# The prologue of a gated delta-rule layer: gates inside the first q/k stage, norms by Ln and Exp, and another order of loads

**Profile.** The page is one execution under the profiler, slowest core; times in us unless marked ns, Lnnn a source line. Parts: engine busy times, 40 slices in busy tenths (PEclk is TensorE's granted clock), DMA queues, the critical chain, the costliest instruction groups (busy, mean ns, idle before and its releaser), DMA issues.

```text
span 2456.8 us, 70811 instructions
## 1 busy us (share of the span) xinstructions
PE 2364.1 (96%) x29120; PEld 2047.3 (83%) x29120; DVE 1908.6 (78%) x3293; ACT 1414.0 (58%) x2644; POOL 1785.7 (73%) x1696
## 2 busy tenths in 40 slices
PE   6758999999999999999999999999999999999999
PEld 5547888888888888888888888888888888788888
DVE  5676898888898989898989888888888888642222
ACT  5745666666666666666666666666665554423232
POOL 2587988898888888888888888797978971432322
PEclk9878999999999999999999999999999999999999
DMA  4212112112121212121212121212121111000000
GB/s 129 58 33 65 52 37 61 30 50 41 50 41 50 40 50 41 50 41 50 41 50 41 50 41 50 41 50 41 46 40 44 32 36 64 1 9 17 9 17 18
DMA packets 238865, 105.02 MB, mean 43 GB/s; under 512 B 218080, under 2 KB 227040, under 8 KB 234080
## 3 DMA queue, kind: packets, MB, share of 16 engines
q1 hardware_dynamic: 170832, 83.13, 12.6%
q10 hardware_dynamic: 67584, 17.05, 3.0%
q0 software_dynamic: 144, 0.52, 0.1%
HBM read 61.08 MB, written 39.58 MB: 41 GB/s over the span
## 4 chain that ended last, share of the span: by engine, by line
PE 93%; ACT 2%; DVE 2%; issue 2%; POOL 1%; DMA 1%; POOLq 0%; ACTq 0%; DVEq 0%
PE psA L725 15%; PE psW L851 15%; PE psB L725 15%; PE psS L725 12%; PE psO L841 10%; PE psT L821 4%; PE psW L927 4%; PE psR L832 3%; PE psR L773 3%; PE psA L927 2%; PE psB L927 2%; PE psR L927 2%; PE psS L927 2%; PE psR L779 1%; DVE conv L1351 1%
## 5 line engine op out<-in xcount | busy, mean ns | idle before, releaser
L1351 DVE SCALAR_TENSOR_TENSOR conv<-psA,taps_v,conv 128x496 f32<-128x496 f32 (+2 forms) x768 | 546.6, 712 | 11.2 <-ACT conv L1123 0.7
L1387 DVE SCALAR_TENSOR_TENSOR acc<-psW,rstd,acc 128x256 f32<-128x256 f32 x1024 | 424.1, 476 | 122.8 <-PE psW L851 74.4
L282 POOL TENSOR_TENSOR solve<-solve,step_tmp 128x62 f32<-128x62 f32 (+17 forms) x496 | 442.4, 892 | 38.9
L1351 DVE SCALAR_TENSOR_TENSOR conv_half<-psS,taps_qk,conv_half 128x496 f32<-128x496 f32 (+2 forms) x648 | 461.0, 711 | 7.7
L280 POOL TENSOR_TENSOR step_tmp<-solve 128x62 f32<-128x62 f32 (+17 forms) x496 | 411.9, 830 | 32.0
L851 PE MATMUL psW<-wo_hi,y_halves 128*128 128x256 f32 x2048 | 398.7, 293 | 3.6 <-DVE acc L1387 3.6
L620 POOL TENSOR_TENSOR rstd<-ms,half 128x8 f32<-128x8 f32 x128 | 209.5, 1636 | 225.8 <-ACT ms L1158 225.8
L851 PEld LDWEIGHTS psW<-wo_hi,y_halves 128*128 128x128 f32 x2048 | 316.0, 191 | 4.4 <-DVE acc L1387 4.1
L841 PE MATMUL psO<-mixbuf,vtok 128*128 128x128 f32 x2048 | 288.4, 284 | 31.7 <-issue 24.5
L841 PEld LDWEIGHTS psO<-mixbuf,vtok 128*128 128x128 f32 x2048 | 257.4, 193 | 51.9 <-issue 25.7
L851 PE MATMUL psW<-wo_lo,y_halves 128*128 128x256 f32 x1024 | 289.2, 282 | 0.0
(11 more groups left out here) (262 smaller groups left out, 5566.2 us busy)
## 6 DMA issues: line engine op xcount, KB each, us to landing
prods_d<-rows ACTq DMA_DIRECT2D x128, 130.0 KB, 2.9
solve<-prods_d SPq DMA_DIRECT2D x16, 1040.0 KB, 4.8
mix_d<-solve SPq DMA_DIRECT2D x16, 1024.0 KB, 3.9
mixbuf<-mix_d SPq DMA_DIRECT2D x128, 112.0 KB, 2.9
wvz_in<-in_w_vz SPq DMA_DIRECT2D x16, 516.0 KB, 4.1
wqk_in<-in_w_qk SPq DMA_DIRECT2D x16, 260.0 KB, 2.7
acc<-in_x SPq DMA_DIRECT2D x8, 512.0 KB, 6.5
wo_in<-in_w_o SPq DMA_DIRECT2D x16, 256.0 KB, 4.4
```

Source lines behind the costliest of these rows:

```text
L282: lambda: eng.tensor_tensor(rows_, rows_, tmp, ALU.subtract))
L1351: return dve.scalar_tensor_tensor(d, s, w[:, TAPS - 1 - j:TAPS - j], d, ALU.mult, ALU.add)
L1387: last = dve.scalar_tensor_tensor(acc[:, quad + q, :], psWv[:, q, :], rstd[:, u // NV % 2, par, q:q + 1], acc[:, quad + q, :], ALU.mult, A ...
```

**Timings so far.**

| what | us |
|---|---|
| median of 3 runs | 2460.73 (2459.85 to 2460.86) |
| the profiled execution's own time | 2458.59 |
| its span | 2456.8 |
| TensorE (PE) busy | 2364.1 (96%) |
| GpSimd (POOL) busy | 1785.7 (73%) |
| VectorE (DVE) busy | 1908.6 (78%) |
| ScalarE (ACT) busy | 1414.0 (58%) |
| PE busy in 600 to 1000 of the span | 399.96 of 400 |
| PE busy in 300 to 600 of the span | 293.6 of 300 |
| PE busy in 1800 to 2200 of the span | 392.4 of 400 |

**Reference program.**

```python
q = _l2norm(q)
kk = _l2norm(kk)
beta = jax.nn.sigmoid(b_raw)
g = -jnp.exp(A_log) * jax.nn.softplus(a_raw + dt_bias)
decay = jnp.exp(g)
...
def step(state, inp):
    q_t, k_t, v_t, b_t, d_t = inp
    state = state * d_t[..., None, None]
    Sk = jnp.einsum('bhi,bhij->bhj', k_t, state)
    delta = (v_t - Sk) * b_t[..., None]
    state = state + jnp.einsum('bhi,bhj->bhij', k_t, delta)
    o = jnp.einsum('bhi,bhij->bhj', q_t, state)
    return (state, o)
...
y = o * jax.nn.silu(zz)
y = y * jax.lax.rsqrt(jnp.mean(y * y, axis=-1, keepdims=True) + 1e-06) * norm_w
out = jnp.einsum('btv,ov->bto', y.reshape(B, T, VDIM), W_out)
```

**Change tried.** The looked-up matrices are loaded by four transfers straight into the block-diagonal tile, where before one transfer was followed by four copies on ScalarE and VectorE; the second chunk of x is loaded behind them. The gates' matmuls, which stood behind the first q/k stage, go into it behind its second projection and first products, with ScalarE's and VectorE's parts of the gates among the chunks. The q/k stages of heads 1 and 2 become one stage of 12 chunks, with a second set of taps. GpSimd builds the decays' differences of head 0 before the products come; the inverse norms of head 0 are exp(-0.5 ln(x)) on ScalarE, with one correction step on GpSimd, where GpSimd took powers before. The mixing matrices are loaded by v head, each with a semaphore of its own, and the products of head 1 are loaded ahead of the store of head 0's matrices. In the periods the decays' exponentials go to odd slots.

```diff
                     if n == MASK:
-                        exps[((s + 2) // NU, (s + 2) % NU)] = kk + 1
+                        u = s + 3 - s % NV
+                        exps[(u // NU, u % NU)] = kk + 1
...
             load_x(0)
-            load_x(1)
             sp.wait_ge(ld_gath, 16)
             sp.dma_start(gathered_d, gath).then_inc(st_gath, 16)
             sp.dma_start(wqk_in[:, :], w_qk[0]).then_inc(ld_wqk, 16)
             sp.wait_ge(st_gath, 16)
-            sp.dma_start(cw, gathered_d.rearrange("(q b) (c d) -> (b c) q d", b=QB, d=T)).then_inc(ld_cw, 16)
-            for g in range(2, NCH):
+            sp.wait_ge(zero_cw, 1)
+            gathered = gathered_d.rearrange("(q b) (c d) -> b c q d", b=QB, d=T)
+            for b in range(QB):
+                sp.dma_start(cw_blk[32 * b:32 * b + 32, :, 32 * b:32 * b + 32], gathered[b]).then_inc(ld_cw, 16)
+            for g in range(1, NCH):
...
-                for b in range(QB):
-                    for v in range(NV):
+                for v in range(NV):
+                    for b in range(QB):
                         sp.dma_start(mixT[32 * b:32 * b + 32, v, q0:q1, 32 * b:32 * b + 32],
-                                     src[b, v, :, q0:q1]).then_inc(loaded, 16)
+                                     src[b, v, :, q0:q1]).then_inc(loaded[v], 16)
 
             def load_mix_parts(kk):
 
                 sp.wait_ge(st_mix, (kk + 1) * 16)
                 if kk:
                     sp.wait_ge(o_mm, kk * NU + 1 - NV)
-                load_mix(kk, 0, NQUAD - QC, ld_mix)
+                load_mix(kk, 0, NQUAD - QC, (ld_mix, ld_mix_second))
                 if kk:
                     sp.wait_ge(o_mm, kk * NU + 1)
-                load_mix(kk, NQUAD - QC, NQUAD, ld_mix_end)
+                load_mix(kk, NQUAD - QC, NQUAD, (ld_mix_end, ld_mix_end))
...
+            sp.wait_ge(g_cums, 2)
+            store_gates(cums_d, gtmp, 0, st_cums)
+            sp.wait_ge(st_cums, 32)
+            load_decays(0)
+            sp.wait_ge(betas_act, 1)
+            store_gates(gates_d[NVH:2 * NVH], graw, NVH, st_betas)
             products(0)
             load_prods(0)
-            sp.wait_ge(g_cums, 2)
-            store_gates(cums_d, gtmp, 0, st_cums)
-            sp.wait_ge(betas_act, 1)
-            store_gates(gates_d[NVH:2 * NVH], graw, NVH, st_betas)
-            sp.wait_ge(st_cums, 32)
-            load_decays(0)
             sp.wait_ge(st_betas, 32)
             load_betas(0)
             load_qk(2)
             sp.wait_ge(diff_ready, 1)
             load_decays(1)
             load_qk(3)
+            products(NCH)
+            sp.wait_ge(solve_chain, 1 + DECAYED)
+            load_prods(1)
             store_mix(0)
+            load_betas(1)
             sp.wait_ge(zero_mix, 1)
             load_mix_parts(0)
...
+                def first_squares():
+
+                    pool.wait_ge(ld_prods, 16)
+                    alone(pool)
+                    diag = solve[:, 0:T * RW][:, 0:(T - 1) * (RW + 1) + 1:RW + 1]
+                    pool.tensor_scalar(norm_sq[:, 0, :], diag, 1e-24, None, ALU.max).then_inc(norms_set, 1)
+                    pool.tensor_scalar(norm_sq[:, 1, :], prods[:, :, 2 * T], 1e-24, None, ALU.max).then_inc(norms_set, 1)
+
+                def first_norms():
+
+                    sq, tmp, inv = norm_sq[:, :, :], norm_tmp[:, :, :], inv_norm[:, :, :]
+                    pool.wait_ge(root_set, 1)
+                    pool.tensor_tensor(tmp, inv, inv, ALU.mult).then_inc(solve_chain, 1 + N_POW - 3)
+                    done[0] += 1 + N_POW - 3
+                    after()
+                    link(pool.tensor_tensor(tmp, tmp, sq, ALU.mult))
+                    after()
+                    link(pool.tensor_scalar(tmp, tmp, -0.5, 1.5, ALU.mult, ALU.add))
+                    after()
+                    link(pool.tensor_tensor(inv, inv, tmp, ALU.mult))
+
+                return (([norms] + [lambda n=n: norm_powers(n) for n in range(N_POW)] if kk else [first_squares, first_norms])
...
+            pool.wait_ge(g_cums, 1)
+            pool.memset(first_of, 0.0).then_inc(zero_mix, 1)
+            differences(0)
+            pool.wait_ge(st_betas, 32)
+            pool.memset(mix[:, :, TH:T, 0:TH], 0.0)
+            qk_rest(1)
             first_parts = solve_parts(0, 1)
+            first_step = BEFORE_STEPS + 1 - N_POW
             for n, piece in enumerate(first_parts):
-                if n == 1 + N_POW + 2:
+                if n == first_step + 7:
+                    qk_rest(2)
+                if n == first_step + 14:
                     vz_rest(0)
-                    pool.wait_ge(g_cums, 2)
-                    pool.memset(first_of, 0.0).then_inc(zero_mix, 1)
-                    pool.wait_ge(st_cums, 32)
-                    pool.memset(mix[:, :, :, :], 0.0)
-                    pool.wait_ge(st_betas, 32)
-                    differences(0)
-                if n == BEFORE_STEPS + 6:
-                    qk_rest(2)
                 piece()
...
+                if first:
+                    pe.wait_ge(wab_split, 1)
+                    for g in range(NCH // 2):
+                        gates_of(g)
                 for w in range(w0, w0 + n_ch - 2):
-                    qk_proj(w + 2, w % 2, (w + 2 - w0) * CH, False)
+                    if w + 2 == 2 * NCH:
+                        pe.wait_ge(wqk_ready, 6)
+                    qk_proj(w + 2, w % 2, (w + 2) % NCH * CH, False)
                     prods_of(w, w % 2)
-
-            def stage1_end(w0, n_ch, between=()):
+                    if w == 0:
+                        for g in range(NCH // 2, NCH):
+                            gates_of(g)
...
+                        pe.wait_ge(ld_mix, (i + 1) * (16 * QB))
+                    if j == 1:
+                        pe.wait_ge(ld_mix_second, (i + 1) * (16 * QB))
...
             stage1(0, NCH, True)
-            pe.wait_ge(wab_split, 1)
-            stage1_end(0, NCH, ((0,), (1, 2)))
-            for g in range(3, NCH):
-                gates_of(g)
+            stage1_end(0, NCH)
             pe.wait_ge(wqk_ready, 4)
-            stage1(NCH, NCH, False)
-            stage1_end(NCH, NCH)
-            pe.wait_ge(wqk_ready, 6)
-            stage1(2 * NCH, AHEAD, False)
+            stage1(NCH, AT_ONCE, False)
             pe.wait_ge(wvz_ready, 4)
             pe.wait_ge(q_conv, EARLY - 1)
             v_proj(0, 0, 0)
-            stage1_end(2 * NCH, AHEAD)
+            stage1_end(NCH, AT_ONCE)
             run_periods(pe, period)
...
+            def first_root():
+
+                act.wait_ge(norms_set, 2)
+                act.activation(inv_norm[:, :, :], norm_sq[:, :, :], ACT.Ln).then_inc(root_ln, 1)
+                act.wait_ge(root_ln, 1)
+                act.activation(inv_norm[:, :, :], inv_norm[:, :, :], ACT.Exp, scale=-0.5).then_inc(root_set, 1)
...
-            def stage1(w0, n_ch, first, behind={}):
-
+            def stage1(w0, n_ch, first, behind, begin=None):
+
+                if begin:
+                    begin[0]()
                 tap_qk(w0, 0, first)
                 tap_qk(w0 + 1, 1, first)
+                if begin:
+                    begin[1]()
...
             act.wait_ge(consts_set, 1)
-            stage1(0, NCH, True)
-            qk_high(1)
-            for n in range(GG):
-                gate_out(n)
-            soft_gates()
-            vz_high(0)
-            betas()
-            stage1(NCH, NCH, False, {2: lambda: decay_exp(0)})
-            qk_high(2)
-            stage1(2 * NCH, AHEAD, False, {AHEAD - 2: lambda: tap_v(0, 0)})
+            def gates_out(*n):
+
+                for g in n:
+                    gate_out(g)
+
+            def gates_done():
+
+                soft_gates()
+                betas()
+
+            stage1(0, NCH, True, {0: lambda: gates_out(0, 1), 1: lambda: gates_out(2, 3), 2: gates_done,
+                                  5: lambda: qk_weights_high(1)})
+            copy_taps(taps_qk).then_inc(taps_set, 2)
+            act.wait_ge(taps_set, 2)
+
+            def first_decays():
+
+                decay_exp(0)
+                act.activation(small[0:1, 6:7], small[0:1, 4:5], ACT.Ln)
+
+            def next_weights():
+
+                qk_weights_high(2)
+                copy_taps(taps_next)
+
+            stage1(NCH, AT_ONCE, False, {0: lambda: vz_high(0), NCH - 3: next_weights, AT_ONCE - 2: lambda: tap_v(0, 0)},
+                   (first_decays, first_root))
+            copy_taps(taps_qk).then_inc(taps_set, 2)
+            act.wait_ge(taps_set, 4)
             run_periods(act, period)
...
-            dve.wait_ge(zero_cw, 1)
-            dve.wait_ge(ld_cw, 16)
-            for b in range(2):
-                last = dve.tensor_copy(cw_blk[32 * b:32 * b + 32, :, 32 * b:32 * b + 32], cw[32 * b:32 * b + 32, :, :])
-            last.then_inc(zero_cw, 1)
...
             dve.wait_ge(wqk_ready, 2)
-            stage1(0, NCH)
+            stage1(0, 3)
             for n in range(GG):
```

(76 more changed lines are left out.)

**After the run.** Change in run time: -0.56%.

The changed kernel takes 2444.91 us (median of 4 runs, 2444.36 to 2445.37) against 2460.29 us (2458.21 to 2460.86) for the kernel before in the same comparison: a ratio of 0.9944, 95% interval 0.9932 to 0.9957. The medians lie 15.4 us apart; the ratio makes it 13.8 us (10.6 to 16.7). The profiled execution of the changed kernel took 2445.37 us with a span of 2443.6 us, 13.2 us less than the profiled span of before; what follows accounts for those 13.2 us.

A forecast was written before the change was run, and what follows sets the result against it. The prediction took the GpSimd chain to head 0's first applied matrix as the bound. Last scaling 4 us sooner, loads 1 us and period waits perhaps 1.5 us were given together as 6.7 us: 2454 us, between 2446 and 2460.

The forecast's parts named there:

- the first applied matrix sets the end: TensorE is busy nearly always from about 200 us, so gains lie ahead of head 0's first applied matrix.
- the products would come later for the gates inside the stage: First q/k stage: gates there load all engines, so head 0's last products, sent at 73.29 before, go at about 98.
- the stall of some 10 us of TensorE in the middle of the stage: First q/k stage: TensorE waits some 10 us while ScalarE holds up the chunks for softplus and sigmoid.
- Clamps, Ln, Exp, correction and scalings: Head 0's solve: these take 6 us from the products' arrival; first decayed product at about 112 us, before 115.55.
- the split of v's weights: GpSimd, head 0's solve: the 2.39 us of splitting now stands among the steps and gives back that much.
- The last products of head 0: End of the first q/k stage: sent only at about 98 us, reaching GpSimd at about 106.
- the mixing started: Start of the prologue: without the copies, the mixing of x starts 2.5 us sooner than 18.77 us.
- VectorE was expected to be free sooner: End of head 0's solve: 12 unbroken chunks free VectorE sooner, for which GpSimd waited 2.85 us before.
- the forecast of 175 us for the last scaling: GpSimd, end of head 0's solve: the last scaling starts at about 175 us, 4 us sooner.
- Loading by v head: Mixing matrices' loads ahead of the first applied matrix: loading by v head gives another 1 us.
- The earlier products of head 1 and the moved exponentials: First periods: together they perhaps take 1.5 us off the waits.
- The strongest way to the other side: First-stage stall some 10 us longer: products at 116 us, chain ends later than before, time 2466 us; slower given chance 0.08.

**Why the prediction was right or wrong.**

The change makes the kernel 15.4 us faster by the medians (2460.29 to 2444.91 us) and 13.2 us by the two profiled spans. The prediction said faster, 2454 us with a range of 2446 to 2460: the direction was right and the gain, 6.7 us, was taken at about half its size. The measured time lies 1.1 us below the range; the ratio of 0.9944, taken of the 2460.73 us from which the prediction started, gives 2447.0, just inside it.

**The main cause.** TensorE is busy nearly throughout from the first applied matrix on, so what counts is when the matrices of head 0 are there; they are applied at 183.89 us instead of 194.04. These 10.2 us, with about 3 us more in the periods, make the 13.2 us by which the profiled span fell. No single part carries them; the largest is the way from the start of the mixing to the first decayed product. By stretches of the two traces:

- the mixing starts 3.9 us sooner (14.88 against 18.77), since the looked-up matrices land in place and no table load and copies follow. With the copies put back, it started at 18.67 and the first applied matrix moved from 183.89 to 188.40;
- from there to the first decayed product it is 91.8 us instead of 96.8, 5.0 us less;
- the solve that follows is 1.8 us longer (65.6 against 63.8), as the splitting of v's weights, 2.38 us, now stands among its steps and GpSimd's wait for VectorE at its end is only 0.7 us shorter (2.13 against 2.85);
- from the last scaling to the first applied matrix it is 11.7 us instead of 14.7, as the transfers of the first v head are issued first. With the old order put back it was 14.6;
- from the first applied matrix to the end it is 2259.7 us instead of 2262.8, as three of the decays' exponentials moved to odd slots. With these in their old slots, three waits of TensorE of 5.6 us together came back, and the stretch was 2262.2.

**The second of these comes of several parts together.** The first decayed product waits for two branches: the products with their norms, and the decays with differences and exponentials. Before, the decays' branch ended last, with the exponentials, and the 15.04 us of powers lay beside it: with Ln and Exp alone put into the kernel before, the product stood at 115.43 instead of 115.55 and the kernel took 2458.81 us against 2459.48. What held the exponentials there was their place in ScalarE's order, behind the taps of the second stage's chunks: in that kernel the differences were done at 108.57 and ScalarE reached the exponentials' table load at 112.41. The changed kernel has them at the head of the second stage. There the norms' branch ends last (the exponentials begin at 94.55 and take 1.58, the products arrive at 100.44): with the powers put back into the changed kernel, the product came at 117.53 instead of 106.63 and the time rose to 2456.85 us. With the gates put behind the first stage again and all else but the order that follows from it as changed, the product came 94.4 us after the start of the mixing, against 91.8 with them inside, and again it waited last, for 6.24 us, for exponentials behind the chunks' taps. So about half of the 5.0 us is there without the gates inside the stage. No run has the exponentials' place alone, the one stage of 12 chunks alone, or the differences ahead of the products alone; what each of these gives is not shown.

**The prediction's steps.** That the first applied matrix sets the end, and that the products would come later for the gates inside the stage, was right. So was the stall of some 10 us of TensorE in the middle of the stage: it is idle for 11.3 of the 20 us from 60 to 80, and the chain that ended last does not run through it. Clamps, Ln, Exp, correction and scalings were put at 6 us and took 6.2; the split of v's weights was put at 2.4 and took 2.38. What was mis-sized:

- The last products of head 0 were to be sent at about 98 us and to reach GpSimd at about 106; they were sent at 92.62 and arrived at 100.44. This is the largest error, some 5.5 us, and the prediction does not show how 98 comes about. Two reasons can be read from the traces: the mixing started at 14.88, not at 16.3, and ScalarE's softplus and sigmoid held the chunks for 10.8 us only (table load at 61.77, end of the sigmoid at 72.57), where the prediction took 13.3, up to the end of VectorE's sums. Together these are 3.9 us; the rest is open.
- VectorE was expected to be free sooner at the end of the solve, which the forecast of 175 us for the last scaling needs for the 2.85 us that GpSimd waited there; the wait was still 2.13, and between 2.1 and 2.9 in every kernel run, with or without the one stage of 12 chunks. This error goes the other way, so the last scaling came at 172.20, 2.8 us before the forecast and not 5.5.
- Loading by v head was put at 1 us and gave 3.0. The price of a transfer's issue on its queue was not read: sixteen took 9.12 us before, 0.57 us each, and TensorE had waited for four more of them than it needed, 2.3 us.
- The earlier products of head 1 and the moved exponentials were put at 1.5 us together; the stretch behind the first applied matrix is about 3 us shorter, and with the exponentials back in their old slots it was as long as before. The waits were in the trace of before (2.8, 1.9 and 1.0 us for the tokens' tile) and were not tied to the three heads whose exponentials move.

The strongest way to the other side, a stall longer by 10 us in the first stage, did not come about; by the prediction's own terms it would have been 2464 us, not 2466.

The Trainium skill, "ScalarE: Activation LUTs", section "What ACT_TABLE_LOAD costs", gives about 1283 ns for a table load and 1380 ns for a drain with it. The first figure agrees with every load here (1.28 us); the second does not show: the exponential after the load at 101.37 us starts at 102.66, 1.29 us later. The Trainium skill, the same page, section "Table sets: the hidden batching unit", has ln and exp in one set with one load. Here the trace has a load between them, at 101.37; a second one, for Ln, stands at 96.15, ahead of the taps, and so outside the 6.2 us.

**What to carry to other kernels.**

Where one operation waits for two branches, shorten the branch that ends last, and then look again: taking the powers out was worth 0.1 us at the first decayed product while the exponentials came late, and putting them back cost 10.9 us once these came early. When an engine's result comes late, look also at what stands ahead of it in that engine's own order. A stall on the busiest engine need not set the end; see first whether the chain that ends last runs through it. And when many small transfers feed one wait, order them by the first use and wait for that part alone: each issue cost 0.55 to 0.58 us in turn here.

**What the runs showed of the hardware.**

A small operation of GpSimd stood nearly still while VectorE scanned. In the run with the gates behind the first stage, GpSimd's multiplication of two 128x64 tiles took 4.34 us at 87.25, against 0.32 us for the same in the changed kernel (103.44); with Ln and Exp alone in the kernel before it took 4.34 us too, beside the scan at 89.45. VectorE's timeline of the first of these runs has, at the same time, the scan over the gates:

```profile
87.06 4.42 DVE L1409 TENSOR_TENSOR_SCAN solve<-mixbuf,solve 128x2048 f32<-128x2048 f32 x1
```

The powers were held up less: before, the four took 15.04 us with the scan of 4.42 us inside them (90.55 to 94.97), and 11.88 us where no scan ran beside them. The Trainium skill, "GPSIMD Engine Reference", section "Key points", says that GpSimd shares its memory interfaces with VectorE and contends with instructions of two inputs from that memory. The scan has two such inputs, and the trace agrees with it: 4.34 against 0.32 us.

It also went the other way. GpSimd's zeroing of a tile beside VectorE's last step of the gates made that step longer; in the kernel after (GpSimd's timeline), and in the kernel before (VectorE's timeline), where no zeroing ran beside it:

```profile
75.14 1.80 POOL L654 MEMSET mixbuf<- 128x2048 f32 x1 [46.27 <-DVE solve L1409]
```

```profile
95.01 1.29 DVE L1345 TENSOR_SCALAR solve<-solve,small 128x2048 f32<-128x2048 f32 x1
```

The step took 2.91 us, from 75.11 on, in the changed kernel and the same in the four variants with the gates inside the stage, and 1.29 us in the three kernels where the zeroing came at another time. In the changed kernel it stands on the chain that ended last. No run moved the zeroing, so what these 1.6 us cost in the end is not shown.
